# First attention with its calls laid out anew: value products ahead, scores in two bunches, roots at the end of the step

## The edit

The four-stage step becomes a five-stage one (q0 the newest batch, q4 the oldest), and every engine gets one flat list of calls in place of the grid by pairs. Each product of banks 6 and 7 has a bank of its own choice; `fill` waits for the last reader of the bank across steps. The scores of a batch come as pairs 0 to 3 in one step, from `turn_terms3(.., 0, ..)`, and 4 to 7 in the next; the first product of v comes a step ahead of the rest; all eight value products of a batch lie in one step; the roots are near the end of VectorE's list. The arithmetic, the shapes and the engine of each call are the same. Each engine's list for one step, in order:

The core of the diff:

```diff
+        STAGES3 = 5
+        QK_AT, V_AT, G_AT = (0, 1), (0, 1, 0, 0), (1, 0, 1, 1)
+        NORM_AT, FACTOR_AT = (0, 0), (1, 0, 1, 0)
+        TERMS_AT = ((0, 0), (1, 0))
+        X3T_AT, Y3T_AT, Y3_AT = 0, 1, 1
...
-            readers = [[], []]
-
-            def fill(x, after, now):
-                for semaphore, value in readers[x]:
-                    pe.wait_ge(semaphore, value)
-                for semaphore, value in now:
-                    pe.wait_ge(semaphore, value)
-                readers[x] = after
+            last_reader = [None, None]
+
+            def fill(x, reader, q, per_batch, count):
+
+                if last_reader[x]:
+                    semaphore, stage, a, c = last_reader[x]
+                    n = now[stage].n if stage < STAGES3 else now[-1].n - (stage - STAGES3 + 1)
+                    pe.wait_ge(s[semaphore], a * (n - 1) + c)
+                last_reader[x] = (reader, now.index(q), per_batch, count)
                 return ring[x]
 
-            def scores(att, g):
-
-                wait(pe, s["relu_made"], PAIRS * (att.n - 1) + g - 1)
-                if g == 0:
-                    pe.wait_ge(s["qkT_act"], 2 * att.n)
-                    pe.wait_ge(s["qkT_dve"], 2 * att.n)
+            def scores(q, g):
+
+                wait(pe, s["relu_made"], PAIRS * (q.n - 1) + g - 1)
+                if g % 4 == 0:
+                    pe.wait_ge(s["qkT_act"], 2 * (q.n - 1) + g // 4 + 1)
+                    pe.wait_ge(s["qkT_dve"], 2 * (q.n - 1) + g // 4 + 1)
...
+            def qk_product(q, j):
+                b = fill(QK_AT[j], "qk_copied", q, 2, j + 1)
+                pe.wait_ge(s["x3T_made"], q.n)
...
+            def gate_product(q, k):
+                b = fill(G_AT[k], "silu_made", q, 4, k + 1)
+                pe.wait_ge(s["x3T_made"], q.n)
...
+            def turn_terms3(q, c, t):
+                b16 = fill(TERMS_AT[c][t], "qkT_dve" if t else "qkT_act", q, 2, c + 1).bitcast(F16)
+                pe.wait_ge(s["terms_made"], q.n)
...
+            now = []
+
+            def half(q0, q1, q2, q3, q4):
+                now[:] = (q0, q1, q2, q3, q4)
+                for x in range(2):
+                    if last_reader[x]:
+                        semaphore, stage, a, c = last_reader[x]
+                        last_reader[x] = (semaphore, stage + 1, a, c)
...
+            pipeline(pe, half, STAGES3)
...
-                dve.tensor_copy(o_norm[:], ring[1][:, 0:2 * HALF]).then_inc(s["o_norm_made"], 1)
+                dve.tensor_copy(o_norm[:], ring[NORM_AT[hf]][:, 0:2 * HALF]).then_inc(s["o_norm_made"], 1)
...
             def gate_aggregate(q, b):
-
+                wait(dve, s["o_made"], 4 * (q.n - 2) + b + 1)
...
+            def roots(q):
+                wait(dve, s["qk_scaled"], q.n - 1)
+                wait(dve, s["v_made"], q.n - 1)
+                dve.wait_ge(s["sq_reduced"], 6 * q.n)
+                inverse_root(inv3[:], norm3[:], 6 * HEADS, s["inv_made"])
+
+            def scale_qk(q):
+                qk3 = qk[:].rearrange("q j h d -> q (j h) d")
+                dve.wait_ge(s["inv_made"], q.n)
+                dve.tensor_tensor(qk3, qk3, inv3[:, 0:4 * HEADS].unsqueeze(2).to_broadcast([P, 4 * HEADS, DK]), ALU.mult).then_inc(s["qk_scaled"], 1)
+
+            def take_kT(q, c):
+                wait(dve, s["score_ps"], PAIRS * (q.n - 3) + 4 * c + 4)
+                dve.wait_ge(s["terms_ps"], 4 * (q.n - 1) + 2 * c + 2)
+                dve.tensor_copy(kT[q.p][:, 4 * c:4 * c + 4, :].rearrange("q a t -> q (a t)"), ring[TERMS_AT[c][1]].bitcast(F16)).then_inc(s["qkT_dve"], 1)
...
```

More of the change, by code:

```diff
@@ L507, in _, with half @@
             sp.sem_inc(s["cleared"], 1)
[L509 to L518, removed]
+            def half(*q):
+                if q[0]:
+                    wait(sp, s["x2_made"], q[0].n - 2)
+                    sp.dma_start(x1l[q[0].p][:], rows(x1_dram, (q[0].n - 1) * SEQ, SEQ, 2)).then_inc(s["x1l_landed"][q[0].p], 16)
+                    sp.dma_start(routel[q[0].p][:], rows(route_dram, (q[0].n - 1) * SEQ, SEQ, 2)).then_inc(s["routel_landed"][q[0].p], 16)
+                if q[-1]:
+                    sp.wait_ge(s["x3_made"], q[-1].n)
+                    sp.dma_start(rows(x3_dram, (q[-1].n - 1) * SEQ, SEQ, 2), x3[q[-1].p][:]).then_inc(s["x3_stored"][q[-1].p], 16)
+            pipeline(sp, half, 6)
             for p in range(2):
@@ L637, in _ @@
[L637 to L666, removed]
@@ new lines, in half @@
+            def half(q0, q1, q2, q3, q4):
+                if q0:
+                    gather(q0, 0)
+                if q2:
+                    scale_values(q2)
+                if q3:
+                    factor(q3, 0)
+                if q2:
+                    square(q2, 3)
+                if q0:
+                    gather(q0, 1)
+                if q3:
+                    length_of(q3, 1)
+                if q3:
+                    factor(q3, 1)
+                if q2:
+                    length_of(q2, 0)
+                if q0:
+                    inverse_deviation3(q0)
+                if chain.count:
@@ L667, in half @@
                     chain.restart()
-            pipeline(pool, half)
+            pipeline(pool, half, STAGES3)
             pool.drain().then_inc(s["phases"], 1)
@@ L857, in square_of, with relu @@
[L857 to L865, removed]
+            def relu(q, g):
+                wait(act, s["attn_read"], PAIRS * (q.n - 1) + g + 1 - RING)
+                act.wait_ge(s["score_ps"], PAIRS * (q.n - 1) + g + 1)
+                act.activation(attn[g % RING][:], psum[:, 2 * (g % 2):2 * (g % 2) + 2, :], ACT.Relu).then_inc(s["relu_made"], 1)
@@ new lines, in square, with square_qk @@
+            def square(q, g):
+                act.wait_ge(s["relu_made"], PAIRS * (q.n - 1) + g + 1)
+                r = attn[g % RING]
+                act.activation(r[:], r[:], ACT.Square).then_inc(s["attn_made_act"], 1)
+            def square_qk(q, j):
+                wait(act, s["sq_reduced"], 6 * (q.n - 1) + j - 1)
+                act.wait_ge(s["qk_copied"], 2 * (q.n - 1) + j + 1)
+                act.activation(squares[j][:], qk[:, j, :, :].rearrange("q h d -> q (h d)"), ACT.Square).then_inc(s["qk_squared"], 1)
@@ L935, in _, with round_terms, take_qT @@
-            pipeline(act, half)
+            def round_terms(q):
+                wait(act, s["terms_ps"], 4 * (q.n - 1))
+                act.wait_ge(s["qk_scaled"], q.n)
+                act.activation(terms[:, :, :, 0, :].rearrange("q j h d -> q (j h) d"), qk[:].rearrange("q j h d -> q (j h) d"), ACT.Copy).then_inc(s["high_made"], 1)
+            def take_qT(q, c):
+                wait(act, s["score_ps"], PAIRS * (q.n - 3) + 4 * c + 4)
+                act.wait_ge(s["terms_ps"], 4 * (q.n - 1) + 2 * c + 1)
+                act.activation(qT[q.p][:, 4 * c:4 * c + 4, :].rearrange("q a (j t) -> q a j t", j=2),
+                               ring[TERMS_AT[c][0]].bitcast(F16).rearrange("q (a j t) -> q a j t", a=4, j=2), ACT.Copy).then_inc(s["qkT_act"], 1)
@@ new lines, in half @@
+            def half(q0, q1, q2, q3, q4):
+                if q1:
+                    take_x3T(q1)
+                if q2:
+                    relu(q2, 1)
+                if q2:
+                    relu(q2, 2)
+                if q1:
+                    square_qk(q1, 0)
+                if q1:
+                    square_qk(q1, 1)
+                if q1:
+                    take_v(q1, 0)
+                if q1:
+                    square_v(q1, 0)
+                if q1:
+                    take_v(q1, 1)
+                if q1:
+                    take_v(q1, 2)
+                if q3:
+                    square_aggregate(q3, 3)
+                if q2:
+                    relu(q2, 3)
+                if q1:
+                    square_v(q1, 1)
+                if q1:
+                    square_v(q1, 2)
+                if q2:
+                    relu(q2, 4)
+                if q1:
+                    take_v(q1, 3)
+                if q1:
+                    square_v(q1, 3)
+                if q1:
+                    tanh_of_gate(q1, 0)
+                if q2:
+                    square(q2, 2)
+                if q2:
+                    gate_tanh(q2, 1)
+                if q2:
+                    square_aggregate(q2, 0)
+                if q2:
+                    relu(q2, 5)
+                if q1:
+                    tanh_of_gate(q1, 1)
+                if q1:
+                    tanh_of_gate(q1, 2)
+                if q2:
+                    square_aggregate(q2, 1)
+                if q3:
+                    tanh_of_norm(q3, 1)
+                if q1:
+                    round_terms(q1)
+                if q1:
+                    gate_tanh(q1, 0)
+                if q2:
+                    relu(q2, 6)
+                if q1:
+                    take_qT(q1, 0)
+                if q2:
+                    relu(q2, 7)
+                if q1:
+                    tanh_of_gate(q1, 3)
```

(209 more changed lines are left out.)

296 lines of the change are left out of this document (76 added, 220 removed).

## The computation

```python
qg = split_heads(tokens @ Wqg, HEADS)          # HEADS = 16
kv = split_heads(tokens @ Wkv, HEADS)
queries, gates = (qg[..., :DIM_KEYS], qg[..., DIM_KEYS:])     # DIM_KEYS = 16
keys, values = (kv[..., :DIM_KEYS], kv[..., DIM_KEYS:])       # DIM_VALUES = 64
queries, keys, values = (l2norm(queries), l2norm(keys), l2norm(values))
sim = jnp.einsum('bhid,bhjd->bhij', queries, keys)
attn = jnp.square(jax.nn.relu(sim))
aggr = jnp.einsum('bhij,bhjd->bhid', attn, values)
out = tanh_norm(aggr) * jnp.tanh(jax.nn.silu(gates))
out = out.transpose(0, 2, 1, 3).reshape(b, n, h * d)
return out @ Wout
...
x = x + _L1_attn_ref(_layernorm(x, axis=-1), L1_attn_Wqg, L1_attn_Wkv, L1_attn_Wout)
```

## Baseline

| | |
|---|---|
| time, median of 3 | 1841.23 us (1838.09 to 1843.12) |
| profiled execution: time, span | 1840.37 us, 1838.7 us |
| granted clock, mean of the span | 0.786 |
| busy, of the span | PE 66%, PEld 43%, DVE 62%, ACT 41%, POOL 48% |
| first attention, batch | first add of a batch at 493.1 us, last at 1161.7 us |

### Profiler output for the unedited kernel

How to read it: one execution, slowest core, us unless ns; L and a number is a source line. 1 busy time by engine, 2 the same in 40 slices (tenths; PEclk the granted TensorE clock), 3 DMA queues, 4 the chain that set the end, 5 groups by cost and what they waited for, 6 DMA issues and landing times. The chain is left out here.

```text
span 1838.7 us, 28678 instructions
## 1 busy us (share of the span) xinstructions
PE 1221.7 (66%) x8794; PEld 789.0 (43%) x8795; DVE 1130.9 (62%) x2728; ACT 755.0 (41%) x1270; POOL 882.6 (48%) x1080
## 2 busy tenths in 40 slices
PE   3434332557888888787887787267777767637784
PEld 1223121324555555555555555133333433326674
DVE  6788860166666666666666663177777787743231
ACT  1101101245555555555555553045555665522221
POOL 2356666544554545455545523334444544425554
PEclk8555555578898888888888899678888799878777
DMA  4000003500000000000000000300000000001110
GB/s 131 26 20 23 14 14 58 117 10 1 8 9 8 7 6 6 6 3 3 6 6 6 7 4 7 103 6 19 10 18 17 13 13 17 12 14 48 41 40 11
DMA packets 73500, 40.93 MB, mean 22 GB/s; under 512 B 23955, under 2 KB 68860, under 8 KB 73428
## 3 DMA queue, kind: packets, MB, share of 16 engines
q1 hardware_dynamic: 50674, 24.02, 4.7%
q0 software_dynamic: 20384, 11.67, 3.1%
q10 hardware_dynamic: 2370, 4.35, 0.8%
HBM read 31.12 MB, written 23.87 MB: 30 GB/s over the span
## 5 line engine op out<-in xcount | busy, mean ns | idle before, releaser
L1805 DVE TENSOR_REDUCE terms<-psum 128x4 bf16<-128x1024 f32 x128 | 157.0, 1227 | 51.2 <-PE psum L1300 44.4
L852 ACT ACTIVATE attn<-psum 128x1024 f32<-128x1024 f32 x128 | 130.4, 1019 | 111.0 <-PE psum L1126 110.9
L1142 PE MATMUL psum<-attn,v 128*64 128x256 f32 x1024 | 144.9, 405 | 42.5 <-DVE attn L1627 30.9
L631 POOL DMA_INDIRECT yg<-ye_dram,routel x128 | 146.5, 1144 | 41.3 <-issue 36.9
L950 ACT ACTIVATE prob<-psum 128x512 f32<-128x512 f32 x256 | 139.6, 602 | 42.9 <-PE psum L1264 38.5
L570 POOL DMA_INDIRECT xe_dram<-rows_out,route x128 | 131.3, 1026 | 39.6 <-issue 39.3
L1163 PE MATMUL psum<-ident,o_factor 128*64 128x128 f32 x1024 | 87.4, 342 | 69.6 <-DVE silu_g L1697 49.3
L1163 PEld LDWEIGHTS psum<-ident,o_factor 128*64 128x64 f32 x1024 | 79.0, 178 | 88.2 <-DVE silu_g L1697 55.3
L1142 PEld LDWEIGHTS psum<-attn,v 128*64 128x64 f32 x1024 | 64.5, 140 | 100.2 <-issue 46.6
L1627 DVE TENSOR_TENSOR attn<-attn 128x1024 f32<-128x1024 f32 x80 | 98.9, 1237 | 1.0 <-issue 0.8
L1300 PE MATMUL psum<-highT,q_highT 64*128 64x256 bf16 x512 | 59.9, 319 | 57.6 <-DVE terms L1805 51.7
(11 more groups left out here) (303 smaller groups left out, 3185.1 us busy)
## 6 DMA issues: line engine op xcount, KB each, us to landing
x4n_dram<-x4n SPq DMA_DIRECT2D x16, 256.0 KB
w<-in_w POOLq DMA_DIRECT2D x48, 64.0 KB, 2.2
x_in<-in_x SPq DMA_DIRECT2D x8, 256.0 KB, 2.8
xe_dram<-zero_rows SPq DMA_DIRECT2D x8, 256.0 KB, 3.2
x_dram<-x1s SPq DMA_DIRECT2D x8, 256.0 KB, 2.4
xe_dram<-rows_out,route POOLq DMA_INDIRECT x128, 2.1
xe<-xe_dram SPq DMA_DIRECT2D x16, 128.0 KB, 2.4
ye_dram<-ye SPq DMA_DIRECT2D x16, 128.0 KB, 2.3
```

What stands on the lines that cost most here:

```text
L631: pool.indirect_dma_start(yg[fetch.p][:, j, k, :], None, ye_dram, bass.IndirectOffsetOnAxis(ap=where[:, j, K0 + k:K0 + k + 1], axis=0), bo ...
L852: act.activation(r[:], psum[:, 2 * (g % 2):2 * (g % 2) + 2, :], ACT.Relu).then_inc(s["relu_made"], 1)
L1142: mm = pe.matmul(psum[DV * h:DV * h + DV, 4 + b % 2, (g % 2) * SEQ:(g % 2 + 1) * SEQ], v[q.p][:, c, head * DV:(head + 1) * DV], attn[g % R ...
L1805: dve.tensor_reduce(dst[:, :, 2 * m2:2 * m2 + 2], psum[:, 4:6, :].rearrange("q p (b k) -> q p b k", b=2), AX, ALU.max, negate=True).then_i ...
```

## A guess before measuring

TensorE was taken to bound the first attention, idle 8.4 us a batch; 5 x 15 = 75 us less, some 3 us back, so 1841.2 - 72 = 1769 us, 8 times in 10 between 1725 and 1815 us.

## Measured

Change in run time: -7.4%.

The changed kernel took 1705.52 us (median of 4, 1703.56 to 1708.79) against 1842.17 us for the kernel before (median of 4): 136.7 us less, ratio 0.9263 with a 95% interval of 0.9242 to 0.9284. The profiled execution took 1703.56 us, its span is 1701.8 us (before: 1838.7).

What follows compares the result with a forecast made beforehand.

Steps and rivals of the forecast that it cites:

- its idle time, 8.4 of 44.6 us a batch: TensorE in the first attention: waits between queues, worth 8.4 x 15 = 126 us in whole, not all expected to go.
- 5 us a batch for idle time and clock together: First attention: expected gain from the new queue order, 5 x 15 = 75 us less.
- 23 fills a batch of two PSUM banks: First attention, new lists: these fills follow each other, a reason not all idle time goes; no separate size given.
- one gate product held behind VectorE's inverse roots and scaling of q and k: First attention, new lists: one gate half still queued there holds bank 0 for 6.2 us, so some idle time stays.
- a factor that passes four engines in one period: First attention: a factor must pass TensorE, VectorE, GpSimd and ScalarE within one period, limiting the gain; no separate size.
- The fifth pipeline step: First attention's fill and drain: an added pipeline step was to give back some 3 us of the gain.
- TensorE's longest wait: First attention: factor products wait for VectorE's second gate products behind the inverse roots, 46.2 us, 13 times, 3.5 us a batch.
- a second price of waiting: TensorE behind the 3.6 us gap: 32 factor products took 3.60 us, otherwise 1.97; clock perhaps 1.5 us a batch more.

## Looking back

### Why the prediction had the right direction and the wrong size

The prediction said 1769 us, between 1725 and 1815; the kernel took 1705.5 us. Faster was right, the gain of 72 us was about half of the 136.7 measured, and the time lies outside the range.

**What bounds the kernel there.** The prediction said that TensorE bounds the first attention and that its idle time, 8.4 of 44.6 us a batch, is what the change can win. That held in the main. The same matmuls ran; the batch fell to 36.1 us, of which TensorE is idle 2.6 us. Both 44.6 and 36.1 us are means that take in the last steps, where less work is left; a step with all of its work fell from 47.6 to 39.4 us.

**The step that failed: the size of the recovered time.** The prediction allowed 5 us a batch for idle time and clock together. Measured: 8.5 us. In the eleven steps with all of the work it was 8.2 us a step, 5.9 of idle time and 2.2 of busy time at a higher clock. It took discounts for three hand-overs in the new lists: 23 fills a batch of two PSUM banks, one gate product held behind VectorE's inverse roots and scaling of q and k, and a factor that passes four engines in one period. The gate product was to hold its bank for 6.2 us, read off a stretch in which one root operation took 1.83 us instead of 0.26; in the changed kernel roots and scaling take 4.6 us (698.93 to 703.57). TensorE had another gate product, a value product and scores, some 2.7 us, queued over that, and waited 11.7 us in 12 batches, 1.0 us each. The waits of the factor products for banks and factors came to 0.3 us a batch. A hold is lost time only where the waiting queue has nothing else in front of it; the prediction counted holds, not what lay over them.

**The fifth pipeline step.** It was to cost 3 us at fill and drain. The first batch ended at 493.3 us instead of 493.1: nothing. The last four ends of a batch lie within 108.6 us instead of 145.5, with 780 instead of 867 matmuls left for them, so the drain got shorter too.

**The fourth block.** 10.1 us of the difference of the spans lie behind the stage, in unchanged code. In the traces of six kernels that change only the first attention, the time from the last batch's end to the end of the span was 670 to 684 us, beside 677.0 before and 666.9 changed. What moves it was not settled, so some 10 us of the 137 are not put down to the layout.

**The waits named.** The prediction read TensorE's longest wait (46.2 us over 600 us, factor products behind a gate product that is behind the roots) as 3.5 us a batch to win. As a single cause this was wrong. With VectorE's second pair of gate products moved ahead of the roots the old kernel took 1857.1 us, with the factor moved ahead of GpSimd's gathers too 1855.0 us, against 1844.1 us for the kernel before on the same chip. The gap ahead of the factor products closed, and a wait of 7.6 us for a square opened two calls on. Some 2.7 us of it come from a collision of that square with GpSimd's scaling of the values (3.91 us instead of 1.22); the other 4.9 us are about what the two waits of before made together. With the gap filled by 2.8 us of matmuls whose result nobody reads, the old kernel took 1832.8 us, 11 us less with that work in it: so much at least the higher clock is worth there.

**The main cause.** In the old layout VectorE's serial stretch (roots, scaling of q and k, split of the terms) and TensorE's work alternated: while one ran, the other's queue stood at a call that needed it. The new lists keep TensorE supplied over that stretch with scores, norms, a factor and value products. What shows it is one call: with the first transposes put ahead of that work in TensorE's list, and five stages, the bank of each product and the bunches of scores as changed, the kernel took 1866.1 us, 0.95% more than the kernel before, and some 153 us more than the changed one. TensorE's idle time was 8.5 us a batch as before the change and its clock 0.82. A part of that idle time, 1.7 us a batch, comes from the new order in the bank that transposes and norms share. So five stages and two bunches are not enough by themselves. The layout of the scores matters too: with all scores of a batch in one bunch behind all of its transposes the changed kernel took 1820.3 us. So does the place of the calls that free banks: with one gate product and one output scaling, which read the two shared banks, moved behind the roots in VectorE's list it took 1764.3 us. The three losses, 153, 108 and 57 us by the ratios to the kernel before, sum to more than the gain, so the gain can't be shared out over the parts of the change. No run varied the number of stages, the choice of banks or the place of the value products alone, so what each of these is worth, and whether the fifth stage is needed, is not shown.

**The clock.** It falls behind TensorE's gaps. It does not go by the sum of idle time: with gate products and factor moved ahead in the old kernel TensorE was idle 10.2 us a batch at a mean clock of 0.89, with the transposes early 8.5 us at 0.82. Windows of the kernel before (from:to, length, TensorE's busy time first of the engines), over the gap, behind it, behind two shorter gaps (1.65 and 1.07 us), and in the part of the step where TensorE is kept busy:

```profile
705.00:708.60 3.60, 0.05 (x2) 0.00 (x0) 3.46 (x8) 1.34 (x3) 2.96 (x5) 1.00 0.01 1
708.90:711.50 2.60, 2.60 (x28) 2.60 (x28) 0.96 (x2) 0.58 (x1) 2.60 (x1) 0.50 0.02 2
716.90:721.50 4.60, 4.34 (x20) 3.54 (x19) 4.43 (x13) 1.02 (x1) 1.33 (x2) 0.50 0.00 0
726.50:750.50 24.00, 21.91 (x161) 12.86 (x158) 15.32 (x27) 17.24 (x26) 13.94 (x12) 1.00 0.05 12
```

The third figure from the end is the granted clock, 1.00 for 2.4 GHz and 0.50 for 1.2 GHz. In the steady part the output product had 490 ns a matmul before and 386 ns changed, the factor product 343 and 294 ns. The prediction had the clock as a second price of waiting, with perhaps 1.5 us a batch; 2.2 us a step were measured. The Trainium skill, in "TensorE: Matmul & The Clock Gate", section "What's actually happening", says that the gate lets through half or all of the pulses by how busy TensorE has been of late. The windows above agree: 0.50 right behind the gap, 1.00 where TensorE was busy 21.9 of 24 us.

### What to carry to other kernels

Before moving the call that the longest wait names, look at the next calls of both queues: if a serial stretch of another engine follows, closing one wait only opens the next (here waits of 3.6 and 1.65 us became one of 7.6 us). The useful measure is how much ready work the bounding engine has in its queue over the other's longest serial chain; one call in the wrong place (the transposes ahead of 4.7 us of ready work) cost some 153 us. Expect gains above the plain idle time where gaps also halve TensorE's clock.

### What the runs showed of the hardware that was not expected

VectorE's square of 128x1024 floats takes 1.22 us, but one beside GpSimd's scaling of the values took 4.91 us. The timelines of VectorE and GpSimd in the changed kernel:

```profile
753.09 1.21 DVE L1760 TENSOR_TENSOR attn<-attn 128x1024 f32<-128x1024 f32 x1
756.31 4.91 DVE L1760 TENSOR_TENSOR attn<-attn 128x1024 f32<-128x1024 f32 x1 [2.01 <-ACT attn L863]
...
756.49 3.64 POOL L650 TENSOR_TENSOR v<-v,inv 128x2048 f32<-128x2048 f32 x1
```

The columns are start us, length us. The square ended 1.09 us after GpSimd's operation did (761.22 and 760.13 us), as if its own work began only then. Behind it the copies of q and k came late, TensorE waited 2.30 us for them, and its clock was 0.50 from 763.5 to 765.5 us. The mean of the squares rose from 1212 to 1598 ns (520 to 1120 us). The Trainium skill, in "SBUF — State Buffer", section "Who interferes with whom", says that a tensor_tensor of VectorE with both inputs in SBUF contends with GpSimd's reads; the trace agrees, 4.91 us against 1.22. The kernel before paid in another place: a 128x96 root operation took 1.83 us instead of 0.26 beside GpSimd's square.

In the changed kernel the collision comes in seven of the eleven full steps. Four steps, from one end of a batch to the next, with it, without, with and without (the engines in the order PE, PEld, DVE, ACT, POOL):

```profile
654.20:695.00 40.80, 37.17 (x273) 23.73 (x272) 33.91 (x62) 24.96 (x38) 23.53 (x20) 0.93 0.03 7
695.00:732.20 37.20, 34.45 (x273) 22.06 (x272) 30.43 (x64) 25.29 (x38) 25.65 (x21) 1.00 0.03 8
732.20:773.10 40.90, 35.94 (x273) 22.51 (x272) 33.82 (x64) 25.16 (x38) 25.03 (x20) 0.96 0.03 7
773.10:810.20 37.10, 34.35 (x273) 22.07 (x272) 30.33 (x63) 25.19 (x38) 25.61 (x20) 1.00 0.04 8
```

The seven steps with it take 40.6 us in the mean, the four without 37.2 us. As an estimate from this difference the collision costs the changed kernel 7 x 3.4 = 24 us; no run took the overlap away and left all else. It does not explain the losses told above: with the scores in one bunch no square of the twelve full steps took over 1.25 us, and a step still took 46.2 us; with the transposes early a step without the collision took 46.8 us.
